# The addition of the bonus term to an item's numerator: VectorE in the place of GpSimd

## The diff under test

GpSimd's addition num += eu is taken out of its program, and VectorE does it as the last instruction of part 3, behind waits for the item's second backward scan and its own eu. The semaphore num_added is now raised by VectorE. GpSimd keeps the multiplication by sig (scale), now in item order with no addition in between.

```diff
@@ GpSimd
             def items(at):
                 its = ITEMS[at[1]]
                 for item in its:
-                    n, k = nth(at, item), item.k % 2
-                    if item.k:
-                        scale(at, its[item.k - 1])
-                    pool.wait_ge(bwd_done, 2 * n + 2)
-                    pool.wait_ge(eu_v, n + 1)
-                    nc.gpsimd.tensor_tensor(num[:, k, 0:T], num[:, k, 0:T], eu[:, k], ALU.add).then_inc(num_added, 1)
-                scale(at, its[-1])
+                    scale(at, item)
@@ VectorE, scan_part, part 3
                     nc.vector.scalar_tensor_tensor(out=eu[:, k], in0=eu[:, k], scalar=E_CAP, in1=kt_sb[:, k],
                                                    op0=ALU.min, op1=ALU.mult).then_inc(eu_v, 1)
+                    dve.wait_ge(bwd_done, 2 * n + 2)
+                    dve.wait_ge(eu_v, n + 1)
+                    nc.vector.tensor_tensor(num[:, k, 0:T], num[:, k, 0:T], eu[:, k], ALU.add).then_inc(num_added, 1)
```

## The computation

```python
def _bi_wkv(r, k, v, w, u, time_emb):
    ek = jnp.exp(jnp.minimum(kf, 30.0)); ekv = ek * vf
    # nf, df: scans of ekv and ek forward in time; nb, db: backward
    euk = jnp.exp(jnp.minimum(u[None, None, :] + kf, 30.0))
    num = nf + nb - ekv + euk * vf          # euk * vf is the bonus term
    den = df + db - ek + euk
    base = jax.nn.sigmoid(r) * (num / jnp.maximum(den, 1e-08))
    return base * (0.8 + 0.2 * tf)
...
x = x + attn(bi_wkv_1(x, fside, fside, ...), ...)
x = x + ffn(bi_wkv_2(x, fside, fside, ...), ...)
```

## Where the time went without the edit

| | before |
|---|---|
| median of 3 runs (lowest to highest) | 891.82 us (890.87 to 893.0) |
| profiled execution: its own time, its span | 893.15 us, 891.4 us |
| TensorE matmuls busy | 709.8 us (80%) |
| VectorE (DVE) busy | 605.4 us (68%), 871 instructions |
| ScalarE (ACT) busy | 423.8 us (48%) |
| GpSimd (POOL) busy | 82.9 us (9%), 67 instructions |
| chain that ended last, by engine | PE 47%, DVE 28%, issue 9%, ACT 9%, POOL 1% |

### Its profile

One profiled execution on the slowest core, in us unless ns is written; L12 is line 12 of the kernel. 1 busy time (PEld: TensorE's weight loads), 2 busy tenths in 40 slices (PEclk: granted clock), 3 DMA queues, 4 the chain that ended last, 5 costly groups with the idle time before them and its releaser, 6 DMA issues.

```text
span 891.4 us, 9524 instructions
## 1 busy us (share of the span) xinstructions
PE 709.8 (80%) x2874; PEld 314.1 (35%) x2874; DVE 605.4 (68%) x871; ACT 423.8 (48%) x593; POOL 82.9 (9%) x67
## 2 busy tenths in 40 slices
PE   1459776559999997558999898558999998669996
PEld 1224332214333444213344355123343355123344
DVE  3997647995765467997657456998657456886414
ACT  2533326654553335672644344753645342664542
POOL 3220000320000000220000000122000000110000
PEclk9979887769999999677999999777999999779998
DMA  5504203031130313130320303130302311132011
GB/s 146 197 0 112 54 1 95 24 82 30 44 71 22 83 51 94 35 94 0 71 56 15 93 26 105 59 74 20 71 11 60 72 47 49 47 71 50 22 34 49
DMA packets 64456, 52.13 MB, mean 58 GB/s; under 512 B 8240, under 2 KB 49456, under 8 KB 64432
## 3 DMA queue, kind: packets, MB, share of 16 engines
q1 hardware_dynamic: 55984, 47.64, 20.9%
q10 hardware_dynamic: 8448, 4.20, 1.6%
HBM read 22.33 MB, written 4.19 MB: 30 GB/s over the span
## 4 chain that ended last, share of the span: by engine, by line
PE 47%; DVE 28%; issue 9%; ACT 9%; DMA 3%; SPq 2%; ACTq 1%; POOL 1%; DVEq 0%; POOLq 0%
PE scratch L607 7%; PE mix_v L636 7%; PE unit L564 6%; PE unit L552 6%; DVE num L1140 4%; DVE maxima L1221 3%; PE unit L659 3%; DVE den L1138 3%; DVE num L1135 3%; DVE den L1132 3%; PE unit L624 2%; DVE ek L1124 2%; PE unit L686 2%; DVE eu L1147 2%; PE unit L594 2%
## 5 line engine op out<-in xcount | busy, mean ns | idle before, releaser
L1221 DVE TENSOR_REDUCE maxima<-scratch 128x1 f32<-128x512 f32 x256 | 167.8, 687 | 82.7 <-PE scratch L607 80.5
L636 PE MATMUL mix_v<-probs,v_sb 128*32 128x512 f32 x512 | 155.9, 693 | 77.2 <-ACT probs L945 73.8
L945 ACT ACTIVATE probs<-unit 128x1024 f32<-128x1024 f32 x128 | 128.6, 1016 | 125.6 <-PE unit L624 118.7
L639 PE MATMUL mix_s<-probs,sum_w 128*32 128x512 f32 x512 | 155.7, 693 | 0.0
L607 PE MATMUL scratch<-stack 96*128 96x512 f32 x256 | 130.6, 560 | 18.9 <-DVE maxima L1221 17.5
L624 PE MATMUL unit<-stack 97*128 97x512 f32 x256 | 116.2, 542 | 2.0 <-ACT probs L945 2.0
L495 POOL TENSOR_TENSOR num<-num,eu 128x512 f32<-128x512 f32 x32 | 47.2, 1475 | 559.4 <-DVE eu L1147 559.4
L607 PEld LDWEIGHTS scratch<-stack 96*128 96x128 f32 x256 | 50.9, 202 | 99.4 <-DVE maxima L1221 68.6
L624 PEld LDWEIGHTS unit<-stack 97*128 97x128 f32 x256 | 48.8, 210 | 82.4 <-issue 68.7
L564 PE MATMUL unit<-wv_sb,h 128*128 128x512 f32 x128 | 66.3, 615 | 0.6 <-ACT sign_t L996 0.6
L636 PEld LDWEIGHTS mix_v<-probs,v_sb 128*32 128x32 f32 x512 | 20.2, 115 | 129.9 <-ACT probs L945 87.8
(11 more groups left out here) (180 smaller groups left out, 1066.8 us busy)
## 6 DMA issues: line engine op xcount, KB each, us to landing
stack<-parts SPq DMA_DIRECT2D x192, 128.0 KB, 2.5
f_in<-in_fside_BxSxS SPq DMA_DIRECT2D x32, 256.0 KB, 2.9
x_in<-in_x SPq DMA_DIRECT2D x16, 256.0 KB, 3.2
x_res<-in_x SPq DMA_DIRECT2D x16, 256.0 KB, 2.8
out<-x ACTq DMA_DIRECT2D x16, 256.0 KB, 2.3
probs<-in_L_ffn_weight SPq DMA_DIRECT2D x1, 1024.0 KB, 5.7
wq_sb<-in_L_attn_Wq SPq DMA_DIRECT2D x1, 1024.0 KB, 7.7
wk_sb<-in_L_attn_Wk SPq DMA_DIRECT2D x1, 1024.0 KB, 9.7
```

The lines of the kernel that those rows point to most:

```text
L636: nc.tensor.matmul(mix_v[64 * pr + D * j:64 * pr + D * j + D, :], v_sb[:, t, D * h:D * h + D], probs[:, slot(g, s), j, :], start=(t == 0), ...
L639: mm = nc.tensor.matmul(mix_s[64 - 64 * pr + D * j:64 - 64 * pr + D * j + D, :], sum_w[:], probs[:, slot(g, s), j, :], start=(t == 0), sto ...
L945: nc.scalar.activation(probs[:, slot(g, s)], use.mem[:], ACT.Exp, scale=SCALE).then_inc(use.free, 1)
L1221: nc.vector.tensor_reduce(maxima[:, g % 2, i:i + 1], use.mem[:], AX.X, ALU.max).then_inc(use.free, 1)
```

## Measured

New time over old: 1.0152, so slower.

With the addition on VectorE the kernel took 906.42 us (901.72 to 906.94, 4 runs), against 891.64 us before (890.87 to 893.0). The ratio is 1.0152, 95% interval 1.0116 to 1.0189: 14.8 us slower by the medians. The profiled execution took 906.87 us, its span is 905.2 us, 13.8 us more than the span before.

The account below looks back on a forecast made before the run. VectorE was taken to bound the kernel early in a batch, its eu leading through two maxima to TensorE's scores later. First stage -0.9, middle batches +2.0, last batch +0.2 us sum to +1.3 us; forecast 892.9 us, range 888.5 to 898.

Parts of the forecast that it names:

- VectorE pays 0.73 us per addition: End of each item's scans: each of 32 additions takes VectorE 0.73 us with the wait for eu, 23 us in all.
- GpSimd's work had been stretching VectorE's: VectorE's ek and ekv beside GpSimd's work: the earlier scaling disturbs one instruction instead of two; ekv 1.65 against 0.69 us.
- The early items of each middle batch: Hoisted item gains 0.2 us, next two 0.6 each; the item before the split loses 0.3, the next is even.
- The first stage: Start of the kernel: about 0.3 us gained for each of three items, -0.9 us.
- The last two items of a middle batch: End of each middle batch: their maxima were not disturbed by GpSimd, so each loses 0.73 us on the chain.
- The item before them: Sixth item of each middle batch: loses 0.3 us.
- The last batch is about even: Last batch: about even, +0.2 us in the sum.
- The rival of 908 us: Earlier scaling blocks ek and ekv, most of 23 us stays on VectorE's path: about 908 us; slower by over 0.2%: 0.35.

## Afterwards

### Why the prediction was wrong

The forecast was 892.9 us, no change that matters, with a range up to 898 us; the kernel took 906.42 us against 891.64 us, a ratio of 1.0152 (1.0116 to 1.0189). The sum behind the forecast was +1.3 us (on the 891.82 us known then it gives 893.1 us); the profiled spans differ by 13.8 us.

The main cause: in the items 5 to 7 of a middle batch (counted from 0) and item 3 of the last batch, the late ones, the new addition stands ahead of the row maxima, TensorE cannot write the next scores until those maxima have freed its banks, and behind the longer wait its clock falls to half in the third of a middle batch's four groups of heads, and stays there longer in the last batch. With all 32 additions on VectorE, but the ten late ones moved behind the maxima of a step, the kernel took 892.85 us, ratio 1.0001 (0.9988 to 1.0015). So the place of ten additions is all of the loss. With the additions left ahead of the maxima and TensorE given spare products in the waits it took 896.23 us; about 4 us of that gain lie in half-rate stretches that the kernel before had too, so about 6 of the 14.8 us came back, with VectorE's order untouched.

Of the 13.8 us by which the span grew, the half rate behind the waits makes 5.1 us in the third groups of the middle batches and 2.3 us in the last batch, by what the spare products took away there; the waits themselves make 5.4 us in the same places and in the fourth groups, and the second groups lost 2.8 us; the early items gave 2.6 us back, and 0.8 us is the sum of the rest, up and down (in it 1.7 us behind the fourth group of the second middle batch, where the granted clock was 0.97 in the place of 1.00).

Point by point:

- *VectorE pays 0.73 us per addition.* About right: the instruction takes 0.69 us, and TensorE's wait behind one grew by 0.78 us, from 0.63 to 1.41 us.
- *GpSimd's work had been stretching VectorE's, so that much of this comes back.* Right: VectorE's busy time rose by 2.4 us for 22.2 us of additions (32 x 0.693). Of VectorE's own instructions, the product ekv fell from 35.5 to 25.9 us in all, the cap on ek from 22.7 to 19.7 us, the cap on sig from 9.8 to 6.7 us. The Trainium skill, page "SBUF — State Buffer", section "SBUF: two separate sides", has an exclusive lock on a pair of ports that VectorE and GpSimd share: of a GpSimd instruction and certain VectorE instructions, the one that starts first gets the pair for the whole instruction, and the other fully blocks. The trace agrees, with ek at 1.18 us beside GpSimd and 0.43 us alone.
- *The early items of each middle batch gain 0.2, 0.6 and 0.6 us and lose 0.3 us: about -1.1 us.* The sign was right, the size not: the first groups gained 0.7, 0.3 and 0.3 us. GpSimd's multiplication by sig, which took 1.27 us where I read it in the trace before, took 1.71 us once it began beside VectorE's quotient, and it still held ek up, to 1.18 us. The first stage, of four items, gained 1.3 us where 0.9 was forecast.
- *The last two items of a middle batch lose 0.73 us each on the chain.* This is the step that failed. The last of them lost 0.8 us, as forecast. The one in the third group lost 2.5 us: 0.8 us of wait, and 1.7 us because the products behind it ran at half rate (four in 3.55 us instead of 1.88, granted clock 0.68 over 5.4 us instead of 1.00). I priced a longer wait of TensorE by its length and left its clock out. Over three batches this term alone is 3 x 1.7 = 5.1 us, the largest part of the 12.5 us by which the sum fell short.
- *The item before them loses 0.3 us.* Too small: the second groups, where it stands, lost 0.9, 0.6 and 1.3 us. Their mean granted clock fell too, from 0.80, 0.80 and 0.84 to 0.76, 0.76 and 0.80; how much of the loss that makes is not shown.
- *The last batch is about even.* Wrong by the same mechanism: its fourth item also stands ahead of the maxima. TensorE's wait grew from 1.36 to 2.33 us and it stayed at half rate until 823 us of the span, some 11 us after that wait, where before it was back at full rate some 5 us after it; the second group lost 2.8 us. With spare products in that wait the group lost 0.5 us; in two other kernels with the item still ahead of the maxima it lost 1.5 and 1.6 us.
- *The rival of 908 us: the earlier scaling blocks ek and ekv alike, nothing is given back.* Its time came near by accident. Its mechanism did not happen: ekv was stretched in 4 of its 32 uses, against 14 before, and with the early additions alone on VectorE the kernel took 891.34 us, ratio 0.999 (0.9978 to 1.0002).

That the half rate comes from TensorE's idling is shown by the spare products: with four of them in the third group's wait, and nothing else changed, the half-rate stretch left that group (0.85 us lost there in the place of 2.5) and a like one appeared in the fourth group, whose wait stood open; with spare products in the fourth group's wait too it left both. In all the traces the third groups say the same: behind a wait of 1.39 to 1.42 us the half rate came in all six (the change as it stands, and the ten late additions alone), behind 0.26 to 0.63 us in none of fifteen (before and the other four kernels). The Trainium skill, page "TensorE: Matmul & The Clock Gate", section "What's actually happening", says that a monitor gates the array's clock to 1.2 or 2.4 GHz by how busy TensorE has been. The traces agree in direction: more work in the waits of the third and fourth groups gave a granted clock of 1.00 in both.

What stays open: which wait is answered by a slow stretch. A wait of 1.3 us in the fourth group brought none in the whole change, but a slow stretch that cost 1.7 us when the third group's wait was filled. So the length of a wait does not decide it alone. The kernel that had only the ten late additions on VectorE took 903 to 908 us three times and 896.57 us once, and there is no trace of the last. The early gain is seen between single profiled executions alone (spans of 889.5 and 889.3 us, with the late additions on GpSimd or behind the maxima, against 891.4 us before), and the times do not resolve it.

### What to carry to other kernels

An instruction moved to another engine costs by who waits for the next instruction of that engine: ahead of the row maxima ten additions of 0.69 us cost about 15 us, behind them nothing. Where TensorE is the one that waits, look at its granted clock behind the wait and price the half-rate stretch as well as the wait. Before moving work off GpSimd for the sake of VectorE's stretched instructions, see what GpSimd does next: here its remaining scaling moved into the gap and stretched the same instruction, ek, to the same 1.18 us.

### What the runs showed of the hardware that was not expected

- In the third group of each middle batch a wait of TensorE that grew from 0.63 to 1.41 us was followed by products at half rate: the same four took 3.55 us instead of 1.88 us.
- Taking the slow stretch out of one place can bring it out in another: with the third group filled, the fourth group's products took 3.54 us behind a wait of 1.32 us that had cost nothing more in the changed kernel without spare products (1.88 us behind 1.31 us).
- Spare matmuls paid: 28 more of them made the changed kernel about 10 us faster (906.42 to 896.23 us), some 4 us of it in half-rate stretches that the kernel before had too (55.35 us at a granted clock of 0.97 became 53.38 us at 1.00).
